# A gated unit on one core: the sums are masked by ScalarE in place of VectorE

## Chip, cores and metric

The kernel runs on one core of a Trainium2 chip. The metric is the device time of one execution in microseconds (us), taken as the median of several runs.

## What is computed

A graph network on 50,000 nodes and 50,000 edges, with 128 features a node. Four layers follow each other: a relational convolution pair, an attention layer, a pair of gated units, and a convolution whose weight is evolved by a gated cell. The change is in the second of the two gated units:

```python
def _dmpnn_layer(x, src, dst, edge_attr, W_msg, Wih, Whh, bih, bhh):
    msg = jnp.concatenate([x[src], edge_attr], axis=-1) @ W_msg.T
    agg = jax.ops.segment_sum(msg, dst, num_segments=n_nodes)
    return _gru_cell(agg, x, Wih, Whh, bih, bhh)

def _gru_cell(m, h, Wih, Whh, bih, bhh):
    gi = m @ Wih.T + bih
    gh = h @ Whh.T + bhh
    i_r, i_z, i_n = jnp.split(gi, 3, axis=-1)
    h_r, h_z, h_n = jnp.split(gh, 3, axis=-1)
    r = jax.nn.sigmoid(i_r + h_r)
    z = jax.nn.sigmoid(i_z + h_z)
    n = jnp.tanh(i_n + r * h_n)
    return (1.0 - z) * n + z * h
```

The message product is linear, so the kernel sums the gathered rows of a destination first and multiplies the sums by the message weight afterwards.

## The kernel before

The work is a row of passes, one after the other, with a barrier between them: sorting the edges, two convolutions, edge scores, softmax, attention, the evolved weight, two gated units (`first_unit`, `second_unit`), the last convolution (`evolved`) and the order of the output. Edges and nodes lie in slots, 128 partitions by 400 columns. A batch is four columns (`B`), that is 512 rows of 128 features; a pass has 100 batches and one closing batch of one column (`at.fix`), which holds the rows whose run of edges crosses from one partition to the next. Four buffers of each kind go round (`SLOTS`); `agg` and `s_t` have two.

Edges are sorted by destination and one slot of an edge is also one slot of a node. `running_sums` (L339) adds four gathered columns one after the other on VectorE; a flag in `record` (`SAME`) starts the sum anew at a new destination. The sum of a destination is complete in its last slot only. The mask multiplies each column of sums by the flag `END`, so that it leaves the complete sums and zeros elsewhere (`aggregate`, L2693). The masked rows, `agg`, go to TensorE, which transposes them into `s_ps` (`turn`, L2637); ScalarE copies them to `s_t` (`copy_sums`, L2660).

From there, per batch: two products make the message (`message`, L2296), ScalarE copies it (`copy_m`, L2304), six products make the gates (`gates`, L2316 to L2324, in the order reset, reset, update, update, new_h, new_i), ScalarE applies the two sigmoids (`squash`, L2335), VectorE two steps (`gated`, L2344 and L2348), ScalarE the tanh (`candidate`, L2354), VectorE mixes old and new (`mix`, L2363 to L2367), TensorE transposes back (`turn_out`, L2371), VectorE adds the residual `x` (`add_x`, L2705) and takes moments (`stats`, L215 to L229), GpSimd takes the root (L243), VectorE makes the shift (L252, L255), and ScalarE normalizes with relu (`relu`, L262).

Every engine has one queue that it works through in order. The function `batches` writes it out: for each iteration b, each stage in the order listed, for batch b minus its lag. In the second unit the orders are:

- TensorE: tails and `turn` (lag 0), `message` (1), `turn_out` (5), `gates` (2)
- ScalarE: `copy_sums` (0), `copy_m` (1), `candidate` (3), `relu` (8), `squash` (2)
- VectorE: sums (0), `aggregate` (0), `add_x` (6), `mix` (4), `stats` (6), `gated` (3), the shift (7)
- GpSimd: gathers (0), root (9); SyncE: the store of the sums (2), loads and stores

The second number of a stage that has one, 1, means that it also runs for the closing batch. `Carry` stores every batch of sums to memory, fetches the rows at the ends of the partitions' runs (L382), and adds the tails, a product with `carries` (L392), on VectorE (L398); the closing batch is masked from that.

The attention pass masks its sums on ScalarE (`take_ends`, L2105).

Of the kernel before, what the change touches and what calls it, by code (L numbers as in the profile page):

```python
# [11 lines left out]
B = 4  # L12
SLOTS = 4
# [8 lines left out]
ALU = mybir.AluOpType  # L22
ACT = mybir.ActivationFunctionType
# [9 lines left out]
SAME, END, HEAVY, FIELDS = 8, 9, 10, 12  # L33
# [63 lines left out]
def batches(turns, *stages):  # L97

    stages = [(*stage, 0)[:3] for stage in stages]
    for b in range(SLOTS * turns + max(lag + more for _, lag, more in stages)):
        for stage, lag, more in stages:
            if 0 <= b - lag < SLOTS * turns + more:
                stage(At((b - lag) // SLOTS, (b - lag) % SLOTS))
# [2448 lines left out]
def second_unit(nc, g, h_table, h_t_table, edges_t, w_msg_t, w_ih_t, w_hh_t, b_ih, b_hh, sums_table, x_table, new_x, scaled):  # L2554
# [3 lines left out]
    with Pass(nc, "unit_b") as w:  # L2558
        cell = Cell(w, g, w_ih_t, w_hh_t, b_ih, b_hh, 1)
        msg_x, msg_e = w.sb("msg_x", [P, D]), w.sb("msg_e", [EDGE_DIM, D])  # L2560
        rows, sums, agg = w.slots("rows", [P, B, D]), w.slots("sums", [P, B, D]), w.slots("agg", [P, B, D], n=2)
# [9 lines left out]
        act_t = w.steps("act_t", "s_t")  # L2571
        pe_t, pe_o = w.steps("pe_t", "s"), w.steps("pe_o", "out")
        dve_s = w.steps("dve_s", *SUMS)
        dve_a = w.steps("dve_a", *[f"agg{j}" for j in range(B)])
        dve_x = w.steps("dve_x", "new")
        carry = Carry(w, g, D, sums, sums_table, dve_s)
        with nc.Block(no_gpsimd_drain=True) as block:

            @block.sync
            def _(sp):  # L2580
                sp.dma_start(msg_x[:, :], w_msg_t[0:D, :]).then_inc(loaded, 16)
                sp.dma_start(msg_e[:, :], w_msg_t[D:D + EDGE_DIM, :]).then_inc(loaded, 16)
                cell.load(sp)

                def load_t(at):
                    if at.has(SLOTS):
                        sp.wait_ge(*cell.pe_m.after(at.back(SLOTS), "m"))
                    sp.dma_start(e_t[at.s][:, 0:at.n, :].rearrange("f b p -> f (b p)"), batch_of(edges_t, at)).then_inc(*got_e.did(at))
                    if at.has(SLOTS):
                        sp.wait_ge(*cell.pe_g.after(at.back(SLOTS), "new_i"))  # L2590
                        sp.wait_ge(*cell.dve_o.after(at.back(SLOTS), "apart"))
                    sp.dma_start(cell.h_t[at.s][:, 0:at.n, :].rearrange("f b p -> f (b p)"), batch_of(h_t_table, at)).then_inc(*got_h.did(at))

                def load_x(at):
                    if at.has(SLOTS):
                        sp.wait_ge(*dve_x.after(at.back(SLOTS), "new"))
                    sp.dma_start(x[at.s][:, :, :], columns_of(x_table, T)[:, at.columns(), :]).then_inc(*got_x.did(at))

                def store_x(at):
                    sp.wait_ge(*dve_x.after(at, "new"))  # L2600
                    sp.dma_start(columns_of(new_x, T)[:, at.columns(), :], new[at.s][:, :, :]).then_inc(*stored_x.did(at))

                def store(at):
                    sp.wait_ge(*norm.applied.after(at, "rows"))
                    sp.dma_start(columns_of(scaled, T)[:, at.columns(), :], out[at.s][:, :, :]).then_inc(*stored.did(at))
                batches(g.turns, (lambda at: carry.store(sp, at), 2), (load_t, 1, 1), (load_x, 3), (store_x, 8), (store, 10))
# [18 lines left out]
            @block.tensor  # L2625
            def _(pe):
                def tails(at):
                    if at.fix:
                        pe.wait_ge(*act_t.after(at.back(1), "s_t"))
                        carry.sum_tails(pe, s_ps[1][:, 0, :])  # L2630

                def turn(at):
                    pe.wait_ge(*dve_a.after(at, f"agg{at.last}"))
                    if at.has(2):
                        pe.wait_ge(*act_t.after(at.back(2), "s_t"))
                    for j in range(at.n):
                        last = pe.transpose(s_ps[at.s % 2][:, j, :], agg[at.s][:, j, :], g.ident[:, :])  # L2637
                    last.then_inc(*pe_t.did("s"))

                def message(at):  # L2640
                    pe.wait_ge(loaded, 2 * 16)
                    pe.wait_ge(*act_t.after(at, "s_t"))
                    pe.wait_ge(*got_e.after(at))
                    cell.message(pe, at, (msg_x[:, :], s_t), (msg_e[:, :], e_t))

                def turn_out(at):
                    pe.wait_ge(*cell.dve_o.after(at, "out"))
                    if at.has(1):
                        pe.wait_ge(*dve_x.after(at.back(1), "new"))
                    cell.turn_out(pe, at, x_ps).then_inc(*pe_o.did("out"))  # L2650
                batches(g.turns, (tails, 0, 1), (turn, 0, 1), (message, 1, 1), (turn_out, 5, 1),
                        (lambda at: cell.gates(pe, at, lambda a: [got_h.after(a)]), 2, 1))

            @block.scalar
            def _(act):
                def copy_sums(at):
                    act.wait_ge(*pe_t.after(at, "s"))
                    if at.has(2):
                        act.wait_ge(*cell.pe_m.after(at.back(2), "m"))
                    act.copy(s_t[at.s][:, 0:at.n, :], s_ps[at.s % 2][:, 0:at.n, :]).then_inc(*act_t.did("s_t"))  # L2660

                def relu(at):
                    if at.has(SLOTS):
                        act.wait_ge(*stored.after(at.back(SLOTS)))
                    norm.apply(act, at, out[at.s], new[at.s], ACT.Relu)
                batches(g.turns, (copy_sums, 0, 1), (lambda at: cell.copy_m(act, at), 1, 1),
                        (lambda at: cell.candidate(act, at), 3, 1), (relu, 8, 1), (lambda at: cell.squash(act, at), 2, 1))

            @block.vector
            def _(dve):  # L2670
                cell.add_biases(dve)
                norm.prepare(dve)
                dve.memset(sums[SLOTS - 1][:, B - 1, :], 0.0).then_inc(cleared, 1)
                dve.wait_ge(cleared, 1)

                def add_up(at):
                    dve.wait_ge(*gathered.after(at))
                    if at.has(SLOTS):
                        dve.wait_ge(*carry.stored.after(at.back(SLOTS)))
                    running_sums(dve, g, at, sums, lambda j: rows[at.s][:, j, :], dve_s.did, dve_s.after)  # L2680

                def aggregate(at):
                    if at.fix:
                        carry.add(dve, s_ps[1][:, 0, :])
                    if at.has(2):
                        dve.wait_ge(*pe_t.after(at.back(2), "s"))
                    for j in range(at.n):
                        if at.fix:
                            total = carry.total[:, :]
                        else:  # L2690
                            total = sums[at.s][:, j, :]
                            dve.wait_ge(*dve_s.after(at, f"sum{j}"))
                        dve.tensor_scalar(agg[at.s][:, j, :], total, at.field(g, j, END), None, ALU.mult).then_inc(*dve_a.did(f"agg{j}"))  # L2693

                def add_x(at):
                    dve.wait_ge(*pe_o.after(at, "out"))
                    if at.fix:
                        dve.wait_ge(got_fix, 16)
                    else:
                        dve.wait_ge(*got_x.after(at))  # L2700
                    if at.has(SLOTS):
                        dve.wait_ge(*stored_x.after(at.back(SLOTS)))
                        dve.wait_ge(*norm.applied.after(at.back(SLOTS), "rows"))
                    old = x_fix[:, :].unsqueeze(1) if at.fix else x[at.s][:, :, :]
                    dve.tensor_tensor(new[at.s][:, 0:at.n, :], x_ps[:, 0:at.n, :], old, ALU.add).then_inc(*dve_x.did("new"))  # L2705

                def stats(at):
                    dve.wait_ge(*dve_x.after(at, "new"))
                    norm.take_moments(dve, at, new[at.s])
                batches(g.turns, (add_up, 0), (aggregate, 0, 1), (add_x, 6, 1),  # L2710
                        (lambda at: cell.mix(dve, at, lambda a: [pe_o.after(a.back(SLOTS), "out")]
                                             if a.has(SLOTS) else []), 4, 1),
                        (stats, 6, 1), (lambda at: cell.gated(dve, at), 3, 1), (lambda at: norm.make_shift(dve, at), 7, 1))
# [269 lines left out]
```

## Time and profile before

| | us |
|---|---|
| median of 3 runs | 8387.31 |
| lowest and highest run | 8378.71, 8390.86 |
| the profiled execution | 8376.74 |
| its span in the profile | 8375.0 |
| the second gated unit in it | about 6477 to 7317 |

The profile is one execution. Its engines are PE (TensorE's matmuls), PEld (its weight loads), DVE (VectorE), ACT (ScalarE), POOL (GpSimd) and SP (SyncE, the DMA queue). Times in rows are us from the start of the span unless marked ns. The ends of matmuls are modelled. One fp32 matmul leaves two records.

### The profile page before, as it was taken

How to read it: one execution, taken by the hardware profiler on the slowest of the kernel's cores; microseconds unless marked ns; L12 is line 12 of the kernel's file. 1: busy time of each engine (PE TensorE's matmuls, PEld its weight loads, DVE VectorE, ACT ScalarE, POOL GpSimd, SP SyncE). 2: the span in 40 equal slices, each digit the busy share in tenths (PEclk: the TensorE clock that was granted, in tenths of full speed). 3: DMA queues.
4: the chain of work that ended last, by engine and by line, in shares of the span. 5: the costliest groups of instructions: out<-in, count | busy, mean ns of one | idle time of the engine just before them, and what ended most of it. 6: DMA issues, size and time to landing. Idle time of an engine off the chain costs nothing. (4 is left out here: it accounts for less than half of the span.)

```text
span 8375.0 us, 115169 instructions
## 1 busy us (share of the span) xinstructions
PE 6238.6 (74%) x26815; PEld 3956.5 (47%) x26815; DVE 6355.8 (76%) x23157; ACT 4095.9 (49%) x10545; POOL 5358.3 (64%) x5157
## 2 busy tenths in 40 slices
PE   4466666579999799998663678769998999866300
PEld 1133333258888677776442455535554444334200
DVE  9988888568888899997657799956665999877400
ACT  0055444357777455554331688845554555544200
POOL 0078888768888566654773688754443666477677
PEclk9888888789999999999555899989999999978655
DMA  0033333445555344444663555546665666577533
GB/s 12 14 104 110 110 110 110 97 105 155 157 159 151 126 165 161 159 167 167 198 200 92 161 188 190 185 143 192 190 191 162 201 208 210 189 243 249 173 105 104
DMA packets 1057200, 1280.47 MB, mean 153 GB/s; under 512 B 275001, under 2 KB 639890, under 8 KB 1056402
## 3 DMA queue, kind: packets, MB, share of 16 engines
q1 hardware_dynamic: 927570, 992.83, 36.9%
q0 software_dynamic: 128960, 280.28, 11.4%
q8 instruction: 229, 3.75, 0.2%
q14 instruction: 441, 3.61, 0.1%
HBM read 600.21 MB, written 672.43 MB: 152 GB/s over the span
## 5 line engine op out<-in xcount | busy, mean ns | idle before, releaser
L353 POOL DMA_INDIRECT unit_a_rows<-h,src_of_edge x400 | 389.2, 973 | 463.3 <-DVE unit_a_sums L339 358.9
L929 PE MATMUL sort_at_ps<-sort_free,sort_hi_t 128*128 128x400 f32 x800 | 432.5, 629 | 231.9 <-DVE sort_place L856 231.6
L1137 PE MATMUL second_y_ps<-second_weights,second_rows_t 128*128 128x256 f32 x2400 | 589.1, 382 | 17.7 <-DVE second_messages L1180 17.6
L1180 DVE SCALAR_TENSOR_TENSOR second_messages<-second_y_ps,record,second_messages 128x128 f32<-128x128 f32 x2000 | 542.4, 341 | 43.1 <-PE second_y_ps L1137 42.5
L1137 PEld LDWEIGHTS second_y_ps<-second_weights,second_rows_t 128*128 128x128 f32 x2400 | 456.6, 191 | 89.3 <-DVE second_messages L1180 26.6
L353 POOL DMA_INDIRECT unit_b_rows<-unit,src_of_edge x400 | 408.9, 1022 | 115.4 <-issue 114.2
L1685 POOL DMA_INDIRECT scores_kv<-keys_values,src_of_edge x400 | 403.0, 1007 | 121.9 <-issue 103.3
L353 POOL DMA_INDIRECT evolved_rows<-scaled,src_of_edge x400 | 400.4, 1001 | 122.0 <-issue 116.2
L353 POOL DMA_INDIRECT first_rows<-z_by_node,src_of_edge x400 | 398.8, 997 | 111.4 <-issue 110.6
L547 POOL DMA_INDIRECT embedded<-sort_out,slot_of_node x400 | 396.0, 990 | 110.3 <-issue 107.7
L943 POOL DMA_INDIRECT records<-sort_row,sort_place_i x400 | 385.1, 963 | 121.5 <-issue 91.3
L353 POOL DMA_INDIRECT second_rows<-z,src_of_edge x400 | 387.1, 968 | 113.5 <-issue 110.7
L353 POOL DMA_INDIRECT by_number_rows<-by_slot,slot_of_node x400 | 378.3, 946 | 124.5 <-issue 118.6
L1267 PE MATMUL first_scaled_ps<-first_weights,first_rows_t 128*128 128x256 f32 x1600 | 419.3, 385 | 6.1 <-ACT first_aside L1301 5.9
L1279 PE MATMUL first_y_ps<-first_weights,first_rows_t 128*128 128x256 f32 x1600 | 412.9, 381 | 3.7 <-DVE first_messages L1323 3.4
L1323 DVE SCALAR_TENSOR_TENSOR first_messages<-first_y_ps,record,first_messages 128x128 f32<-128x128 f32 x1200 | 336.3, 342 | 52.8 <-PE first_y_ps L1279 52.6
L1301 ACT ACTIVATE first_aside<-first_scaled_ps,record 128x128 f32<-128x128 f32 x1200 | 349.8, 388 | 40.1 <-PE first_scaled_ps L1267 40.1
L262 ACT ACTIVATE sort_h<-sort_rows,sort_first_shift,sort_first_scale 128x128 f32<-128x128 f32 x400 | 164.7, 482 | 372.6 <-DVE sort_first_shift L255 372.6
L1279 PEld LDWEIGHTS first_y_ps<-first_weights,first_rows_t 128*128 128x128 f32 x1600 | 304.9, 191 | 47.3 <-DVE first_messages L1323 5.7
L929 PEld LDWEIGHTS sort_at_ps<-sort_free,sort_hi_t 128*128 128x128 f32 x800 | 161.7, 229 | 320.0 <-DVE sort_free L874 302.5
L1105 POOL TENSOR_TENSOR second_messages<-second_messages,second_aside 128x512 f32<-128x512 f32 x100 | 126.6, 1266 | 289.5 <-DVE second_messages L1180 289.2
L1267 PEld LDWEIGHTS first_scaled_ps<-first_weights,first_rows_t 128*128 128x128 f32 x1600 | 290.2, 191 | 42.5 <-issue 7.7
(535 smaller groups left out, 20092.3 us busy)
## 6 DMA issues: line engine op xcount, KB each, us to landing
x_h<-second_x_h SPq DMA_DIRECT2D x100, 512.0 KB, 4.8
keys_values<-second_kv SPq DMA_DIRECT2D x100, 512.0 KB, 5.5
sums_wide<-unit_a_sums SPq DMA_DIRECT2D x100, 384.0 KB, 2.4
z_by_node<-sort_out SPq DMA_DIRECT2D x100, 258.0 KB, 3.8
sort_rows<-in_x SPq DMA_DIRECT2D x100, 256.0 KB, 2.9
first_own<-embedded SPq DMA_DIRECT2D x100, 256.0 KB, 3.3
sums_a<-first_sums SPq DMA_DIRECT2D x100, 256.0 KB
first_old<-embedded SPq DMA_DIRECT2D x100, 256.0 KB, 4.9
```

Source lines behind the costliest of these rows:

```text
L262: last = act.activation(out[:, j, :], rows[:, j, :], function, bias=self.shift[at.s][:, j:j + 1], scale=self.scale[at.s][:, j:j + 1])
L353: pool.indirect_dma_start(out=slots[at.s][:, j, 0:width], out_offset=None, in_=table[:, :], in_offset=bass.IndirectOffsetOnAxis(ap=numbers ...
L547: pool.indirect_dma_start(out=by_slot[:, :], out_offset=bass.IndirectOffsetOnAxis(ap=g.pos[:, column:column + 1], axis=0), in_=out(at)[:, ...
L929: pe.matmul(at_ps[j % 2][:, :], hi_t[at.s][:, j, :], free[j % 2][:, :], start=True, stop=False)
L943: pool.indirect_dma_start(out=records[:, :], out_offset=bass.IndirectOffsetOnAxis(ap=place_i[at.s][:, j:j + 1], axis=0), in_=row[at.s][:, ...
L1137: last = pe.matmul(self.y_ps[h][:, k, :, :], self.rows_t[at.s][:, c + k, :], self.weights[:, a:b, :], start=True, stop=True, skip_group_ch ...
L1180: dve.scalar_tensor_tensor(message, self.y_ps[h][:, k, rel - a, :], at.field(self.g, j, rel), so_far, ALU.mult, ALU.add).then_inc(*self.dv ...
L1267: last = pe.matmul(self.scaled_ps[h][:, k, :, :], self.rows_t[at.s][:, c + k, :], self.weights[:, 2 * h:2 * h + 2, :], start=True, stop=Tr ...
L1279: last = pe.matmul(self.y_ps[h][:, k, :, :], self.rows_t[at.s][:, c + k, :], self.weights[:, a:b, :], start=True, stop=True, skip_group_ch ...
L1301: last = act.activation(out[at.s][:, c + k, :], self.scaled_ps[rel // 2][:, k, rel % 2, :], ACT.Copy, scale=at.field(self.g, c + k, rel))
L1323: dve.scalar_tensor_tensor(message, self.y_ps[h][:, k, rel - a, :], at.field(self.g, j, rel), so_far, ALU.mult, ALU.add).then_inc(*self.dv ...
L1685: pool.indirect_dma_start(out=kv[at.s][:, j, :], out_offset=None, in_=kv_table[:, :], in_offset=bass.IndirectOffsetOnAxis(ap=g.src[:, colu ...
```

## The change

ScalarE gets a new first stage, `aggregate`, which masks the four columns of a batch with a Copy activation whose scale is the flag; it signals once a batch. VectorE's `aggregate` does nothing for the 100 ordinary batches and masks the closing one. TensorE's `turn` waits for ScalarE's semaphore, or for VectorE's in the closing batch. The running sums also wait until ScalarE has masked the batch that used the same buffer before.

```diff
-        dve_a = w.steps("dve_a", *[f"agg{j}" for j in range(B)])
+        act_a, dve_a = w.steps("act_a", "agg"), w.sem("split_agg")
...
                 def turn(at):
-                    pe.wait_ge(*dve_a.after(at, f"agg{at.last}"))
+                    if at.fix:
+                        pe.wait_ge(dve_a, 1)
+                    else:
+                        pe.wait_ge(*act_a.after(at, "agg"))
...
             def _(act):
+                def aggregate(at):
+
+                    if at.has(2):
+                        act.wait_ge(*pe_t.after(at.back(2), "s"))
+                    for j in range(B):
+                        act.wait_ge(*dve_s.after(at, f"sum{j}"))
+                        last = act.activation(agg[at.s][:, j, :], sums[at.s][:, j, :], ACT.Copy, scale=at.field(g, j, END))
+                    last.then_inc(*act_a.did("agg"))
+
...
-                batches(g.turns, (copy_sums, 0, 1), (lambda at: cell.copy_m(act, at), 1, 1),
+                batches(g.turns, (aggregate, 0), (copy_sums, 0, 1), (lambda at: cell.copy_m(act, at), 1, 1),
                         (lambda at: cell.candidate(act, at), 3, 1), (relu, 8, 1), (lambda at: cell.squash(act, at), 2, 1))
...
                         dve.wait_ge(*carry.stored.after(at.back(SLOTS)))
+                        dve.wait_ge(*act_a.after(at.back(SLOTS), "agg"))
                     running_sums(dve, g, at, sums, lambda j: rows[at.s][:, j, :], dve_s.did, dve_s.after)
 
                 def aggregate(at):
                     if at.fix:
                         carry.add(dve, s_ps[1][:, 0, :])
-                    if at.has(2):
                         dve.wait_ge(*pe_t.after(at.back(2), "s"))
-                    for j in range(at.n):
-                        if at.fix:
-                            total = carry.total[:, :]
-                        else:
-                            total = sums[at.s][:, j, :]
-                            dve.wait_ge(*dve_s.after(at, f"sum{j}"))
-                        dve.tensor_scalar(agg[at.s][:, j, :], total, at.field(g, j, END), None, ALU.mult).then_inc(*dve_a.did(f"agg{j}"))
+                        dve.tensor_scalar(agg[at.s][:, 0, :], carry.total[:, :], at.field(g, 0, END), None,
+                                          ALU.mult).then_inc(dve_a, 1)
```

## Rows read from the trace of the kernel before

**Rows 1.** The page: busy us of each engine, share of the span, instructions.

```profile
PE 6238.6 (74%) x26815; PEld 3956.5 (47%) x26815; DVE 6355.8 (76%) x23157; ACT 4095.9 (49%) x10545; POOL 5358.3 (64%) x5157
```

**Rows 2.** Windows: length, busy time of each engine, clock, DMA share, GB/s.

```profile
6900.00:7100.00 200.00, 200.00 (x593) 90.32 (x593) 189.12 (x616) 112.60 (x222) 125.62 (x123) 1.00 0.64 212
...
3000.00:3200.00 200.00, 189.36 (x878) 145.55 (x877) 189.43 (x734) 106.29 (x278) 126.15 (x109) 1.00 0.47 166
```

**Rows 3.** Timeline of TensorE, one batch: start us, us, instruction, idle before.

```profile
6907.03 0.60 PE L2637 MATMUL unit_b_s_ps<-ident,unit_b_agg 128*128 128x128 f32 x4
...
6912.54 1.02 PE L2317 MATMUL unit_b_update_ps<-unit_b_m_t,unit_b_w_ih 128*128 128x512 f32 x2
...
6914.69 0.14 PEld L2637 LDWEIGHTS unit_b_s_ps<-ident,unit_b_agg 128*128 128x128 f32 x1 [0.24 <-issue]
...
6915.12 0.60 PE L2637 MATMUL unit_b_s_ps<-ident,unit_b_agg 128*128 128x128 f32 x4
```

**Rows 4.** Timeline of VectorE, from the last `gated` step to the residual.

```profile
6901.88 0.69 DVE L2348 TENSOR_TENSOR unit_b_inner<-unit_b_new_i_ps,unit_b_inner 128x512 f32<-128x512 f32 x1
...
6902.78 1.51 DVE L339 SCALAR_TENSOR_TENSOR unit_b_sums<-unit_b_sums,record,unit_b_rows 128x128 f32<-128x128 f32 x4
6904.21 0.89 DVE L2693 TENSOR_SCALAR unit_b_agg<-unit_b_sums,record 128x128 f32<-128x128 f32 x4
6905.02 0.68 DVE L2705 TENSOR_TENSOR unit_b_new<-unit_b_x_ps,unit_b_x 128x512 f32<-128x512 f32 x1
```

**Rows 5.** Waits from 6480 to 7285 us (two), and from 7110 (last).

```profile
DVE unit_b_sums L339 <- DMA unit_b_rows<-unit,src_of_edge: 8.2, 3, 2.8
...
PEld unit_b_s_ps L2637 <- DVE unit_b_agg L2693: 25.2, 32, 4.3
...
PEld unit_b_s_ps L2637 <- DVE unit_b_agg L2693: 13.2, 20, 0.9
```

**Rows 6.** Timeline of TensorE: the transposes of batches 2 and 5.

```profile
6487.52 0.66 PE L2637 MATMUL unit_b_s_ps<-ident,unit_b_agg 128*128 128x128 f32 x4 [0.55 <-DVE unit_b_agg L2693]
...
6510.67 0.60 PE L2637 MATMUL unit_b_s_ps<-ident,unit_b_agg 128*128 128x128 f32 x4
```

**Rows 7.** Timeline of several engines: batch 99 and the closing batch.

```profile
7271.20 0.87 DVE L2693 TENSOR_SCALAR unit_b_agg<-unit_b_sums,record 128x128 f32<-128x128 f32 x4
...
7272.19 0.60 PE L2637 MATMUL unit_b_s_ps<-ident,unit_b_agg 128*128 128x128 f32 x4
...
7275.34 0.42 SPq L373 DMA_DIRECT2D sums_narrow<-unit_b_sums  x1
...
7279.64 1.01 POOL L382 DMA_INDIRECT unit_b_carry_got<-sums_narrow,first_end  x1 [10.34 <-DMA sums_narrow<-unit_b_sums]
...
7282.14 0.29 DVE L398 TENSOR_TENSOR unit_b_carry_total<-unit_b_s_ps,unit_b_carry_got 128x128 f32<-128x128 f32 x1 [4.23 <-DMA unit_b_carry_got<-sums_narrow,first_end]
7282.57 0.29 DVE L2693 TENSOR_SCALAR unit_b_agg<-unit_b_carry_total,record 128x128 f32<-128x128 f32 x1
...
7282.92 0.33 PE L2637 MATMUL unit_b_s_ps<-ident,unit_b_agg 128*128 128x128 f32 x1 [2.26 <-DVE unit_b_agg L2693]
```

**Rows 8.** Timeline of ScalarE in attention: a 128x512 activation and the masks behind it.

```profile
5441.82 0.69 ACT L2131 ACTIVATE attend_u_t<-attend_u_ps,attend_b 128x512 f32<-128x512 f32 x1 [0.79 <-issue]
5442.40 1.27 ACT L2105 ACTIVATE attend_ends<-attend_sums,record 128x128 f32<-128x128 f32 x4
```

**Rows 9.** Timeline of ScalarE in the second unit, the end of a turn.

```profile
6911.34 1.63 ACT L262 ACTIVATE unit_b_out<-unit_b_new,unit_b_norm_shift,unit_b_norm_scale 128x128 f32<-128x128 f32 x4
6912.87 0.67 ACT L2335 ACTIVATE unit_b_reset<-unit_b_reset_ps,unit_b_both_b 128x512 f32<-128x512 f32 x1
6913.60 0.69 ACT L2335 ACTIVATE unit_b_update<-unit_b_update_ps,unit_b_both_b 128x512 f32<-128x512 f32 x1
```

**Rows 10.** Timeline of ScalarE in the emptying, two instructions that nothing holds.

```profile
7291.22 0.67 ACT L2335 ACTIVATE unit_b_update<-unit_b_update_ps,unit_b_both_b 128x512 f32<-128x512 f32 x1
7291.78 0.25 ACT L2304 COPY unit_b_m_t<-unit_b_m_ps 128x128 f32<-128x128 f32 x1
```

## Prediction

> **What bounds the kernel now.** I read the busy shares of the whole span first: VectorE 76%, TensorE 74%, ScalarE 49% [rows 1]. They are means over a dozen passes and decide nothing here, so next comes a window in the middle of the pass that the change touches, the second gated unit (6477 to 7317 us). There TensorE is busy all of the time at a granted clock of 1.00 (the 2.4 GHz level), VectorE 95%, ScalarE 56% [rows 2]. Two engines look full, and the time lines separate them.
>
> TensorE's line shows one batch: four transposes of `agg` begin at 6907.03, the products follow, and the next transposes begin at 6915.12 [rows 3]. That is 8.09 us without a hole. VectorE's line for the same stretch has no hole either: sums, masks, adds, one behind the other [rows 4], and what it waited for most in the pass is 8.2 us of gathers in the filling [rows 5]. How fast does it go alone? Its masks stand at 6904.21 and, 45 batches on, at 7271.20, so 8.16 us a batch; TensorE's transposes for the same batches stand at 6907.03 and 7272.19, 8.11 us [rows 3, 4, 7]. VectorE is the slower by a trifle, falls behind, and eats up its lead: of the 32 weight loads that waited for `agg`, 20 lie after 7110 us [rows 5]. So TensorE sets the pace for some 80 batches, VectorE for the last 20. Those cost little: from the transposes of batch 2 (6487.52) to those of batch 99 (7272.19) it is 784.67 us. The first three of these intervals, in which TensorE has no transposes back yet, take 23.15 us (to 6510.67) [rows 6, 7]; 94 of 8.09 us are 760.5; the excess is 1.0 us.
>
> This is the first conclusion: relieving VectorE can give back hardly more than 1 us in the steady part, because TensorE has no hole to close.
>
> **What the change removes and adds.** Removed: four masks a batch on VectorE, from 6904.21 to the next instruction at 6905.02, 0.81 us [rows 4]. That takes it from 8.16 to 7.35 us a batch, below TensorE's 8.09, which then covers it. Added: four Copy activations with a scale on ScalarE, first in its turn. This pass has none like them, but attention has the same instruction, 128x128 from the sums with the END field as scale: four in a row take 1.27 us from first start to last end, right behind a 128x512 activation [rows 8]. ScalarE's busy time goes from 4.5 (56% of 8.09) to 5.8 us a batch, so its throughput is no limit. No DMA is added or moved; SP's and POOL's programs are the same.
>
> What matters is the place. In front of the masks of batch b+1 stands `squash` of batch b-2, the last stage of ScalarE's turn b, and its second activation waits for the update gate, the fourth of six gate products in TensorE's iteration b. Queued behind the masks are ScalarE's copies of that turn; queued behind the transposes that wait for them is TensorE's whole next iteration. So I follow this loop, from the start of TensorE's transposes:
>
> - to the start of the update activation: 6907.03 to 6913.60, 6.57 us. TensorE sets it: the update products end at 6913.56 (6912.54 + 1.02), while the activation before, from 6912.87, would hand over at 6913.43 [rows 3, 9].
> - update activation to first mask: 0.56 us, the distance of the next start when nothing holds it (7291.22 to 7291.78) [rows 10].
> - four masks: 1.27 us [rows 8].
> - end of the last mask to TensorE: 0.06 us, as from VectorE's mask at the end of the pass (7282.57 + 0.29) to the transpose at 7282.92 [rows 7].
> - a weight load that nothing hides: 0.06 us, since that transpose took 0.33 us, where a usual one takes 0.27 (four start 0.11 apart and are over 0.60 after the first start). Today the load starts at 6914.69, 0.43 us ahead, under the last gate product [rows 3].
>
> Sum: 6.57 + 0.56 + 1.27 + 0.06 + 0.06 = 8.52 us, against 8.09. Behind the update gate TensorE has only two products left, 1.72 us (three starts take the 2.58 us from 6912.54 to 6915.12). The shortfall is 0.43 us in every batch, as a hole ahead of TensorE's transposes.
>
> Is the sum there when the mask wants it? The second add of `gated` can end only 0.9 us after TensorE's iteration (the last product's tail, then 0.69 us), the sums start 0.90 us after that add starts and take 1.5 us [rows 4]. So the sums of batch b+1 are done some 2.7 us into TensorE's iteration b, and the mask comes at 7.1 us: 4 us of slack. The new wait of the sums on the masks four batches back is long met.
>
> Bounds for the unseen parts. Low: a handover of 0.04 us (TensorE's 6913.56 to ScalarE's 6913.60) and a weight load at no cost give 8.44, so +0.35 us. High: the masks take what the four normalizing activations of this pass take, 1.63 us [rows 9], so +0.79 us. I take 8.52, because the attention row is the same instruction on tiles of the same size and kind.
>
> One rule bears on the high bound. The Trainium skill, "ScalarE: Activation LUTs", section "Rules for kernel authors", tells one to multiply on VectorE, and budgets about 0.3 us an activation plus 0.83 ns an element. By this page, an estimate, the masks would take 1.63 us and the change would cost some 74 us; the attention row says 1.27 us.
>
> Over the pass: the loop holds from the transposes of batch 2 to those of batch 99, 97 intervals (the gates start in iteration 2). 97 x 0.43 = 41.7 us. Minus the 1.0 us of today's VectorE-bound tail. Minus the end: today the closing batch comes 10.73 us after batch 99 (7272.19 to 7282.92), held by the carried sums, which SP stores at 7275.34, POOL fetches at 7279.64, and VectorE adds at 7282.14 [rows 7]. With VectorE some us ahead the store goes out earlier, and the batch waits for TensorE's iteration, the product of the tails and two small VectorE steps: 8.09 + 0.4 + 0.43 + 0.35 = 9.3 us, so 1.4 back. In the filling, one mask of about 0.4 us follows the last sum in place of four on VectorE (0.8): 0.4 back. Sum: 41.7 - 1.0 - 1.4 - 0.4 = +38.9 us.
>
> The granted clock stays: with a hole of 0.43 in 8.52 us TensorE is 95% busy, and the second convolution runs 94.7% busy at 1.00 [rows 2].
>
> The profiled execution took 8376.7 us (span 8375.0), the median of three runs is 8387.3, 10.6 above. The sum is a difference within one pass, so it is put on the median: 8387.3 + 38.9 = **8426 us**.
>
> **The rivals.** *A, the masks fit.* If update activation and masks are over within 8.09 - 6.57 - 0.12 = 1.40 us, TensorE never waits, and only 1.0 + 1.4 + 0.4 = 2.8 us come back: 8384 us. For it: ScalarE is idle for 44% of the pass. Against it: the rows make 1.83 us of this stretch, and the idle time lies earlier in the turn, where the order of its queue lets no mask in.
>
> *B, VectorE is the real bound* (the other side). The ends of matmuls are modelled, so a full TensorE could be an appearance; if VectorE's 8.16 us set the pace and the masks overlapped on ScalarE, a batch would fall to 7.35 us and the time by some 97 x 0.75 = 73 us, to 8314 us. It decides if TensorE's transposes can follow each other in less than 8.09 us. For it: VectorE's line without holes. Against it: three gate products in exactly 2.58 us, waits for VectorE in only 32 of 100 batches, and the loop of 8.52 us, which would stand in the way even then. The Trainium skill, "Perfetto Trace Analysis", section "Optimizing Scalar/DVE Operations", says that offloading to ScalarE may make sense when VectorE is saturated; by that rule B's time would come out.
>
> *C, dearer masks.* The high bound: 97 x 0.79 - 2.8 = +74 us, 8461 us. It needs masks that start 0.38 us apart, as the normalizing activations do.
>
> **How the numbers follow.** Less than 0.2% (17 us) either way can't be told from no change. Forecast 0.85, A 0.07, B 0.03, C 0.05. The forecast's own range: the low bound gives 97 x 0.35 - 2.8 = +31, and the shown runs scatter from 9 below to 4 above their median, so 8409 to 8435; widened for the handovers, which no row shows between these two engines, and half way towards A and C: 8403 to 8448. Slower 0.90, same 0.07, faster 0.03.
>
> **What the profile after would show.** Transposes of `agg` every 8.5 us, with TensorE idle some 0.4 us ahead of them and released by ScalarE's masks; TensorE 95% busy at a clock of 1.00; four masks in 1.27 us right behind the update activation; VectorE at about 80%, now waiting for the last gate product. The forecast is wrong if the starts stay 8.09 us apart (A), come closer (B), or the masks start 0.38 us apart (C).

## The result, and the profile after

The changed kernel takes 8433.9 us (median of 12 runs), the kernel before 8388.5 us (12 runs), so +45.4 us between the medians. The ratio is 1.0061, 95% interval 1.0032 to 1.0091: slower by 0.6%. The profiled execution has a span of 8424.1 us, against 8375.0, so +49.1 us. The forecast was 8426 us, +38.9. About a quarter of all executions, changed or not (5 of the 12 of the changed kernel, 2 of the 12 of the one before), are some 70 us longer than the others; that comes from another pass (last section), widens every interval, and is why the comparisons below rest first on the traces.

TensorE's time line in the middle of the pass (start us, us, instruction, idle before and what ended it):

```profile
6907.94 0.66 PE L2640 MATMUL unit_b_s_ps<-ident,unit_b_agg 128*128 128x128 f32 x4 [0.23 <-ACT unit_b_agg L2665]
...
6913.51 1.02 PE L2317 MATMUL unit_b_update_ps<-unit_b_m_t,unit_b_w_ih 128*128 128x512 f32 x2
...
6915.23 1.02 PE L2324 MATMUL unit_b_new_i_ps<-unit_b_m_t,unit_b_w_ih 128*128 128x512 f32 x2
6916.48 0.66 PE L2640 MATMUL unit_b_s_ps<-ident,unit_b_agg 128*128 128x128 f32 x4 [0.23 <-ACT unit_b_agg L2665]
```

The transposes stand 8.54 us apart where they stood 8.09 apart [rows 3], and each waits for ScalarE's masks. Two things should be read with care. The 0.23 us idle is not the whole hole: the end of the last product, 6916.25, is modelled with a tail under which the next instruction normally starts. The starts show all of it: from the last gate product to the transposes it is 1.25 us, against the 0.86 us that the product takes [rows 3 gives three such steps in 2.58]. And the four transposes take 0.66 us from first start to last end, not 0.60, as the first weight load is not hidden. 0.39 + 0.06 us are the 0.45 us between 8.54 and 8.09 (0.44 in the medians of the table below).

ScalarE's line shows who holds them:

```profile
6913.19 0.67 ACT L2335 ACTIVATE unit_b_reset<-unit_b_reset_ps,unit_b_both_b 128x512 f32<-128x512 f32 x1
6914.57 0.69 ACT L2335 ACTIVATE unit_b_update<-unit_b_update_ps,unit_b_both_b 128x512 f32<-128x512 f32 x1 [0.70 <-PE unit_b_update_ps L2317]
6915.15 1.27 ACT L2665 ACTIVATE unit_b_agg<-unit_b_sums,record 128x128 f32<-128x128 f32 x4
6917.17 0.59 ACT L2672 COPY unit_b_s_t<-unit_b_s_ps 128x512 f32<-128x512 f32 x1 [0.75 <-PE unit_b_s_ps L2640]
```

ScalarE is idle for 0.70 us ahead of the update activation, waiting for the update gate; the masks come straight behind it, end at 6916.42, and TensorE's load starts 0.05 us later. ScalarE has time to spare, at the wrong place of its turn.

The waits of the pass, 6480 to 7330 us (total us, times, longest), first PE, then PEld, then DVE:

```profile
PE unit_b_s_ps L2640 <- ACT unit_b_agg L2665: 44.4, 100, 16.7
...
PEld unit_b_s_ps L2640 <- ACT unit_b_agg L2665: 126.9, 100, 17.0
...
DVE unit_b_new L2712 <- PE unit_b_x_ps L2371: 76.5, 94, 1.2
```

All 100 batches wait for ScalarE, where 32 had waited for VectorE [rows 5]. VectorE now waits 0.8 us in nearly every batch, for the transposes back: it was relieved, and waits for the engine that it did not hold up. Its sums, which now also wait until ScalarE has masked the batch four before, have no wait for ScalarE in this stretch. The window 6900 to 7100 has TensorE at 97.4% at an unchanged clock, VectorE at 84%, ScalarE at 67%:

```profile
6900.00:7100.00 200.00, 194.81 (x565) 83.69 (x564) 167.30 (x491) 134.66 (x304) 120.88 (x119) 1.00 0.61 199
```

The closing batch, in the lines that answer to [rows 7]:

```profile
7326.07 0.66 PE L2640 MATMUL unit_b_s_ps<-ident,unit_b_agg 128*128 128x128 f32 x4 [0.23 <-ACT unit_b_agg L2665]
...
7328.77 1.01 POOL L382 DMA_INDIRECT unit_b_carry_got<-sums_narrow,first_end  x1 [11.11 <-DMA sums_narrow<-unit_b_sums]
...
7334.71 0.29 DVE L398 TENSOR_TENSOR unit_b_carry_total<-unit_b_s_ps,unit_b_carry_got 128x128 f32<-128x128 f32 x1 [7.80 <-PE unit_b_s_ps L392]
...
7335.38 0.33 PE L2640 MATMUL unit_b_s_ps<-ident,unit_b_agg 128*128 128x128 f32 x1 [0.78 <-DVE unit_b_agg L2699]
```

The fetch is 2.7 us behind batch 99 and not 7.5, VectorE waits for the product of the tails and no longer for the fetch, and the closing batch comes 9.31 us after batch 99 (10.73 before).

So the 49.1 us of the two spans divide like this: 6.2 us lie ahead of the first transposes (6483.69 against 6477.48), nearly all in passes which the change does not touch. In the pass, from batch 0 to 3: 23.97 us against 17.80, +6.2. From batch 3 to 99: 818.4 against 776.9, +41.5. Closing batch: -1.4. The rest, before the first transposes of the pass, in its emptying and in the two passes behind it, is -3.4. Inside the pass only the 6.2 us of the filling were not foreseen; what lies ahead of the pass and behind it is not a term of the forecast, and two traces of one kernel differ there too.

### The profile page after: what moved, and what is told of

It is laid out like the page before. It is cut to its first block and busy times, and to the rows that moved or that the text cites. A ratio compares the mean times of both kernels' runs of the same rounds, so it can differ in the third digit from the quotient of the medians.

```text
span 8424.1 us, 115265 instructions
## 1 busy us (share of the span) xinstructions
PE 6266.6 (74%) x26815; PEld 3956.3 (47%) x26815; DVE 6301.9 (75%) x22757; ACT 4216.6 (50%) x10945; POOL 5353.5 (64%) x5157
## 5 line engine op out<-in xcount | busy, mean ns | idle before, releaser
L1137 PE MATMUL second_y_ps<-second_weights,second_rows_t 128*128 128x256 f32 x2400 | 588.8, 382 | 17.7 <-DVE second_messages L1180 17.7
```

Source lines behind the costliest of these rows:

```text
L1137: last = pe.matmul(self.y_ps[h][:, k, :, :], self.rows_t[at.s][:, c + k, :], self.weights[:, a:b, :], start=True, stop=True, skip_group_ch ...
```

## The experiments

The theory: a loop from TensorE's transposes over the update gate, the update activation and the masks back to the transposes, 8.53 us long and closed by ScalarE's order alone. The rivals: the load of the masks costs wherever it stands; VectorE was the bound and its relief is worth something by itself.

Ratios are to the kernel before on the same chip (for the changed kernel, to the runs named above). The measure that separates the cases is the distance of the transposes of `agg` in each trace, median over batches 6 to 96; beside it the total from batch 3 to 99.

| run | us a batch | batch 3 to 99, us | ratio (95% interval) |
|---|---|---|---|
| before | 8.09 | 776.9 | |
| changed | 8.53 | 818.4 | 1.0061 (1.0032 to 1.0091) |
| ahead | 8.09 | 775.8 | 0.9995 (0.996 to 1.003) |
| by_column | 8.33 | 799.5 | 1.0026 (0.9989 to 1.0063) |
| two_two | 8.09 | 775.7 | 0.9994 (0.9957 to 1.003) |
| three_one | 8.26 | 792.2 | 1.0043 (1.0008 to 1.0078) |
| double | 9.70 | 930.4 | 1.021 (1.0154 to 1.0266) |
| no_mask | 8.09 | 775.8 | 0.9992 (0.9954 to 1.0031) |
| padded | 8.16 | 777.4 | 0.9981 (0.9949 to 1.0013) |
| padded_ahead | 7.75 | 742.6 | 0.9947 (0.9915 to 0.998) |
| both_padded | 7.75 | 742.6 | 0.9906 (0.989 to 0.9923) |
| before_again | 8.09 | 777.5 | one execution, 8457.5 us |
| after_again | 8.53 | 818.3 | one execution, 8487.2 us |

**ahead: the same masks, another place.**

```diff
-                batches(g.turns, (aggregate, 0), (copy_sums, 0, 1), (lambda at: cell.copy_m(act, at), 1, 1),
-                        (lambda at: cell.candidate(act, at), 3, 1), (relu, 8, 1), (lambda at: cell.squash(act, at), 2, 1))
+                batches(g.turns, (copy_sums, 1, 1), (lambda at: cell.copy_m(act, at), 2, 1),
+                        (lambda at: cell.candidate(act, at), 4, 1), (relu, 9, 1), (aggregate, 0), (lambda at: cell.squash(act, at), 3, 1))
```

> The same four masks on ScalarE, but taken ahead: every other stage of ScalarE comes one batch later, and the masks stand between relu and squash, in front of the wait for the update gate. Theory of the loop (update gate, update activation, masks, transposes): the masks end some 6.6 us after the start of TensorE's transposes, well before the next ones, so the transposes follow each other in 8.09 us again, the closing batch still comes 9.3 us after batch 99, and the time is that of the kernel before or up to 3 us less (ratio 0.9995 to 1.0005). Rival, the load itself: 1.3 us of work more on ScalarE, or slower masks, cost whatever their place; then the starts stay 8.53 us apart and the time 40 to 50 us above before (ratio about 1.005). Rival B (VectorE was the bound): starts come closer than 8.09 us, down to 7.4, and the time falls by up to 70 us (ratio 0.992).

The distance is 8.09 us. ScalarE's line in this run:

```profile
6951.05 1.26 ACT L2665 ACTIVATE unit_b_agg<-unit_b_sums,record 128x128 f32<-128x128 f32 x4
6952.22 0.67 ACT L2335 ACTIVATE unit_b_reset<-unit_b_reset_ps,unit_b_both_b 128x512 f32<-128x512 f32 x1
6952.79 0.67 ACT L2335 ACTIVATE unit_b_update<-unit_b_update_ps,unit_b_both_b 128x512 f32<-128x512 f32 x1
6954.57 0.58 ACT L2672 COPY unit_b_s_t<-unit_b_s_ps 128x512 f32<-128x512 f32 x1 [1.12 <-PE unit_b_s_ps L2640]
```

The masks end at 6952.31, and TensorE's transposes start at 6953.94, without an idle entry. The masks fill the time that ScalarE had waited for the gates. Same load, same instructions, no loss: the first rival falls. The relief of VectorE is in this run too, and all that it gives from batch 3 to 99 is 1.2 us (1.7 against the second trace of the kernel before).

**by_column: each transpose waits for its own mask.**

```diff
-                    last.then_inc(*act_a.did("agg"))
+                        act.activation(...).then_inc(*act_a.did(f"agg{j}"))
...
                     for j in range(at.n):
+                        if not at.fix:
+                            pe.wait_ge(*act_a.after(at, f"agg{j}"))
```

> The changed kernel, but each mask signals by itself and each transpose waits for its own column only. Theory of the loop: only the last transpose still stands behind the last mask; from its start to the update activation it is 6.57 - 3 x 0.11 = 6.24 us, so a batch takes 6.24 + 0.58 + 1.27 + 0.12 = 8.21 us, +0.12 over before, and the time is 9 to 15 us above before (ratio about 1.0014), two thirds of the loss gone though the work of every engine is the same. Rival, the load itself: nothing changes, 8.53 us a batch, ratio 1.005.

It is 8.33 us: 0.20 of the 0.44 us, just under half of the loss, is gone with no engine's work changed, where the forecast was two thirds; 0.24 us is left, 0.12 more than forecast. The line of TensorE and its loads tell why.

```profile
6908.38 0.72 PE L2640 MATMUL unit_b_s_ps<-ident,unit_b_agg 128*128 128x128 f32 x4
6908.98 1.10 PE L2296 MATMUL unit_b_m_ps<-unit_b_s_t,unit_b_msg_x 128*128 128x512 f32 x2
```

The masks of this batch run from 6907.45 to 6908.72. The product behind the transposes takes 1.10 us from first start to last end instead of 1.02: its own weight load stands behind the held one and starts only 0.03 us ahead of it (6908.95), where the same load in the kernel before starts 0.11 us ahead (6907.36 and 6907.47). That is 0.08 us; the other 0.04 are not located, since the rows put the four transposes in one. I had counted one bare load and there are two.

**two_two, three_one, double: the dose.**

```diff
-                    for j in range(B):
+                    for j in range(2):
```

This is ScalarE's part of two_two. In three_one it is `range(3)`; in both, VectorE masks the remaining columns and TensorE waits for both engines. In double ScalarE takes all four, each twice, the first of each pair into a spare tile.

> Masks of columns 0 and 1 on ScalarE, first in its turn, columns 2 and 3 on VectorE; TensorE waits for both. Theory of the loop: 6.57 + 0.58 + 0.68 + 0.12 = 7.95 us is less than TensorE's own 8.09, so a batch takes 8.09 us and the time is that of before or up to 3 us less (ratio 0.9995 to 1.0005). Rival, the load in proportion: half of the loss, 8.31 us a batch and +21 us (ratio 1.0025). Rival B: VectorE's 8.16 falls by 0.4 to 7.75 us a batch, -35 us (ratio 0.996).

> Three masks on ScalarE, first in its turn, the fourth on VectorE. Theory of the loop: one start of 0.29 us less, 8.53 - 0.29 = 8.24 us a batch, 0.15 over TensorE's 8.09, so 12 to 15 us above before (ratio 1.0015). With four masks at 8.53, two at 8.09 and eight at 9.70 this makes a line with a knee: 0.29 us a mask above 2.5 masks, nothing below. Rival (three fit, as two did): 8.09 us.

> The changed kernel with every mask taken twice on ScalarE (the first of each pair into a spare tile that nobody reads). Theory of the loop: four more starts at 0.29 us, so 8.53 + 1.17 = 9.70 us a batch, all of it on the path; 97 x 1.61 = 156 us above before (ratio 1.018 to 1.019). Rival (ScalarE's idle time of a third of the pass takes part of it in): less than 9.4 us a batch, ratio below 1.015.

Two masks 8.09, three 8.26, four 8.53, eight 9.70. From four to eight it is 1.17 us, four starts of 0.29; from three to four 0.27; from two to three it bends, at TensorE's own 8.09. A load that cost wherever it stood would have made a line through all points. ScalarE's line in two_two, with masks over 0.25 us before the transposes start at 6954.43:

```profile
6952.92 0.69 ACT L2335 ACTIVATE unit_b_update<-unit_b_update_ps,unit_b_both_b 128x512 f32<-128x512 f32 x1 [0.70 <-PE unit_b_update_ps L2317]
6953.50 0.68 ACT L2664 ACTIVATE unit_b_agg<-unit_b_sums,record 128x128 f32<-128x128 f32 x2
```

**no_mask and padded: each of the two full engines alone.** In no_mask TensorE transposes the sums themselves; the masks of the 100 batches are left out, so it prices the relief and is no version of the kernel. In padded only TensorE gets shorter: the edge half of the message product has 64 rows of weights, and its loads are not hidden as those of 128 rows are.

```diff
-        msg_x, msg_e = w.sb("msg_x", [P, D]), w.sb("msg_e", [EDGE_DIM, D])
+        msg_x, msg_e = w.sb("msg_x", [P, D]), w.sb("msg_e", [P, D])
...
-        s_t, e_t = w.slots("s_t", [P, B, D], n=2), w.slots("e_t", [EDGE_DIM, B, D])
+        s_t, e_t = w.slots("s_t", [P, B, D], n=2), w.slots("e_t", [P, B, D])
...
+                dve.memset(msg_e[EDGE_DIM:P, :], 0.0).then_inc(cleared, 1)
+                for tile in e_t:
+                    dve.memset(tile[EDGE_DIM:P, :, :], 0.0).then_inc(cleared, 1)
```

> The masks of the 100 ordinary batches are left out altogether, so the rows that go into the message product are unmasked running sums; TensorE transposes the sums themselves. VectorE has 0.81 us a batch less than before and ScalarE nothing more. This prices the relief of VectorE alone. Theory: TensorE is the bound, 8.09 us a batch, the time 2 to 4 us under before (ratio 0.9996). Rival B, VectorE is the bound: 7.4 us a batch, 70 us under before (ratio 0.992).

> The kernel before with one change for TensorE alone: the edge half of the message product (64 rows of weights and of e_t) is padded with zero rows to 128, so that its weight loads should hide under the product before, as those of the other products do. TensorE's own time would fall from 8.09 towards 8 x 0.86 + 2 x 0.43 = 7.74 us a batch. VectorE still masks and needs 8.16. Theory (two engines nearly tied): VectorE sets the pace from the start, the transposes come 8.15 us apart, and the time stays within 3 us of before (ratio 0.9997 to 1.0003). Rival (VectorE follows TensorE and has air): 7.74 us a batch, 34 us less (ratio 0.996).

Relief of VectorE alone: 8.09 us, 1.2 us less from batch 3 to 99. Relief of TensorE alone: 8.16 us in the median, which is VectorE's rate, and the total is 777.4 us, within the 776.9 and 777.5 of the two traces of the kernel before. The intervals show the handing over: the first twelve after the filling are 7.75 us, TensorE's new rate, until VectorE's lead is used up; behind them they are 8.1 to 8.5. In padded TensorE now shows holes, and VectorE is the one that never waits for another engine. Window 6900 to 7100, and TensorE's waits from 6700 to 7300:

```profile
6900.00:7100.00 200.00, 194.91 (x589) 91.69 (x588) 189.03 (x613) 107.79 (x218) 123.06 (x122) 1.00 0.64 210
```

```profile
PE unit_b_s_ps L2637 <- DVE unit_b_agg L2697: 13.4, 60, 0.6
```

**padded_ahead and both_padded: both engines.** The masks on ScalarE, ahead of `squash`, and the padding; in both_padded the first gated unit is padded as well.

> The same padding, with the masks on ScalarE ahead of squash (as in the run ahead). VectorE needs 7.35 us a batch, TensorE 7.74. Theory: only now is the relief of VectorE worth something; transposes 7.74 us apart, 96 x 0.35 = 34 us less than before (ratio 0.996), 77 us less than the change as made. Rival (ScalarE's longer turn closes a loop of its own: relu, masks and both sigmoids one behind the other end later than VectorE wants the reset gate): starts 7.9 us or more apart, and less than 20 us gained.

> As padded_ahead, and the edge half of the message product padded to 128 rows in the first gated unit too, where TensorE is busy all the time and VectorE 68%. Theory: each of the two passes is 0.35 us a batch shorter, in the first unit with nothing else changed; some 68 us less than before in all (ratio 0.992). Rival (in the first unit the weight loads behind the edge product wait for something else): only the 34 us of the second unit (ratio 0.996).

Either edit alone gives 1 to 2 us at most in the steady part; together they give 34 us there, 7.75 us a batch. TensorE's line of padded_ahead has the message halves and the transposes in even steps:

```profile
6954.85 0.60 PE L2640 MATMUL unit_b_s_ps<-ident,unit_b_agg 128*128 128x128 f32 x4
6955.29 1.02 PE L2296 MATMUL unit_b_m_ps<-unit_b_s_t,unit_b_msg_x 128*128 128x512 f32 x2
6956.15 1.02 PE L2296 MATMUL unit_b_m_ps<-unit_b_e_t,unit_b_msg_e 128*128 128x512 f32 x2
6957.01 0.60 PE L2371 MATMUL unit_b_x_ps<-ident,unit_b_out_t 128*128 128x128 f32 x4
6957.45 1.02 PE L2316 MATMUL unit_b_reset_ps<-unit_b_h_t,unit_b_w_hh 128*128 128x512 f32 x2
```

With both units padded the kernel takes 8313.8 us (median of 6) against 8390.1, a ratio of 0.9906: 0.9% faster than the kernel before, 76 us where 68 were forecast. In the first unit the transposes stand 8.62 us apart (6102.28 to 6110.90) instead of 8.97 (6105.62 to 6114.59 in the trace of before), the same 0.35 us. Over a hundred batches in each of the two passes that is 69 of the 76 us; the rest is not located.

**before_again and after_again: the filling.**

> The kernel before once more, for the filling of the pass. In its first trace the transposes of batch 3 came 17.8 us after those of batch 0, with TensorE's clock at 1.00 from batch 2 on; in the changed kernel 24.0 us, with the clock at 0.50 until batch 3. If that belongs to the change, this trace shows 17.8 again; if it is the scatter of the first gathers and of the moment at which the clock rises, it can show up to 24.

> The changed kernel once more, for the same question: 24 us if it belongs to the change, between 18 and 24 if it is scatter. The steady part must repeat: 8.53 us a batch.

From batch 0 to batch 3 the kernel before took 23.3 us this time, not 17.8, and the changed one 23.6. The traces of the other runs lie between 17.7 (padded) and 24.3 (by_column). So the kernel before alone scatters by 5.5 us here, and the 6.2 us of the first comparison can't be put down to the change. The windows of before_again show the same sign as the slow filling of the changed kernel: the granted clock stays at 0.50, the 1.2 GHz level, over batches that the first trace of the kernel before had run at 1.00. The window from some 12 to 18 us behind the first transposes of the pass, first in the trace of before, then in before_again, and there also the window behind it:

```profile
6489.00:6495.00 6.00, 6.00 (x15) 2.60 (x15) 2.50 (x9) 1.96 (x3) 4.49 (x5) 1.00 0.68 218
...
6566.00:6572.00 6.00, 5.96 (x10) 2.44 (x11) 2.25 (x8) 1.17 (x2) 4.55 (x5) 0.50 0.85 262
6572.00:6578.00 6.00, 6.00 (x15) 2.61 (x14) 0.81 (x2) 1.37 (x2) 4.47 (x6) 0.82 0.23 59
```

All 13 traces agree on this. Where the 128x512 products drop from 1.9 to 1.0 us within 10 to 12 us of the first transposes, batches 0 to 3 take 17.7 to 18.8 us; where they drop after 14 to 15 us, 20.0 to 20.7; after 17 to 22 us, 22.8 to 24.3. What sets that moment was not tried. It came late in both traces of the changed kernel and in one of the two of the kernel before, so it stays open whether the change makes it late more often.

The steady part of after_again repeats: 8.53 us, 818.3 us.

## Why the prediction was right

Point by point, by its own steps:

- The bounds. TensorE and VectorE nearly tied, TensorE the faster by a trifle: shown. With TensorE shortened VectorE runs at 8.16 us, the value read from [rows 4, 7]; with VectorE shortened TensorE runs at 8.09. "Hardly more than 1 us" was 1.2 us, in ahead, two_two and no_mask alike.
- The loop. Forecast 6.57 + 0.56 + 1.27 + 0.06 + 0.06 = 8.52, measured 8.53. The parts: 6.63 from the transposes to the update activation with its bare load (6907.94 to 6914.57), 0.58 to the first mask, 1.27, and 0.06 to the transposes (6916.42 to 6916.48). The 0.56 was 0.02 short: it was read with a 128x128 copy as the next instruction, and attention's own rows, with a mask there, 5441.82 to 5442.40 [rows 8], would have given the 0.58. That the loop is the cause, and not the load or slower masks, is shown by ahead, by_column and the dose.
- The steady part: 41.7 - 1.0 = 40.7 us forecast from batch 2 on, 41.5 us measured from batch 3 on.
- The closing batch: 9.3 us forecast, 9.31 measured.
- The start of the pass, 0.4 us back: 0.4 in the trace, from the first activity of the pass to the transposes of batch 0. The filling behind it was the term that I took as fixed. In the profiled pair it cost 6.2 us, and in a second pair 0.2 (23.6 against 23.3): a scatter of some 6 us that the range should have named, in which a small part of the change may hide. Without it the terms of the pass add up to 41.5 - 1.4 - 0.4 = +39.7 us in the traces, against +38.9 forecast and +45.4 between the medians; the difference of some 6 us is not located.
- The clock stayed at 1.00 with 97.4% busy; the forecast said 95, because it took the whole hole as idle and not the part that the modelled ends leave visible.
- One sign was read wrong: VectorE was to wait for the last gate product, with about 80% busy. It has 84%, and waits for the transposes back, 76.5 us in 94 waits, and for the last gate product 0.5 us in one. Nothing in the sum hung on it.
- The range. Its ends can't all be redone from the terms: 8426 and the 4 us of scatter give 8430, not 8435, and half way from 8409 towards A's 8384 is 8397, not 8403. The measured 8433.9 lies inside it either way, but with some luck: the range has no room for the two rhythms of the last section, and one more execution of the changed kernel in the longer one would have put its median at some 8462 us, above the upper end.
- The rule of the Trainium skill ("ScalarE: Activation LUTs", "Rules for kernel authors"), by which 1.63 us for four masks and so 0.79 us a batch was estimated, does not hold as a price of their starts: four take 1.27 us here, and eight cost 4 x 0.29 more. Its advice to multiply on VectorE would have been right for this place in the queue only; in ahead ScalarE does it at no cost. The other rule of the Trainium skill, from "Perfetto Trace Analysis", "Optimizing Scalar/DVE Operations", that offloading a saturated VectorE may make sense, came true where TensorE had been shortened as well (padded_ahead) and nowhere else.

Rival A needed masks within 1.40 us of the update activation; two_two, at 0.58 + 0.68 = 1.26, is below this point and pays nothing, three_one, at 0.58 + 0.97 = 1.55, is above it and pays 0.17 us. Rival B fell with no_mask. C fell with the trace.

## What to carry to other kernels

A busy share tells whether an engine has room in a turn, not where; before work is moved to a less loaded engine, find what stands ahead of its new place in that queue, and whether the consumer stands ahead of that again. If so, add up the loop and compare it with the present period: the same four instructions cost 0.44 us a batch behind `squash` and nothing ahead of it. And where two engines are nearly tied, relief of either alone shows next to nothing; judge such an edit together with one for the other engine.

## What was unexpected of the hardware

Weights of 64 rows: their load behind a product of 128 rows, and the load of 128 rows behind them, were not hidden, and filling up with zeros to 128 rows gave 0.35 us a batch in each of two passes, though the product gets twice the rows. In the trace of before the first load of the edge half starts together with its product, at 6908.42; in padded_ahead it starts at 6955.73, 0.42 us ahead of it. In the trace of before the edge product starts 0.95 us after the first half and the transposes back 1.05 us after it, against 0.86 and 0.86 in padded_ahead.

The same program has two rhythms in a pass that nothing here touches. In the first convolution VectorE's sums of one batch stand 10.1 us apart in the first trace of before (2108.36, 2118.47) and 10.8 in before_again (2104.22, 2115.04), for nearly the whole pass; TensorE is at 100% in the one and 97.6% in the other, at the same clock:

```profile
2000.00:2200.00 200.00, 200.00 (x1012) 161.41 (x1011) 163.60 (x674) 153.72 (x475) 174.68 (x159) 1.00 0.52 158
```

```profile
2000.00:2200.00 200.00, 195.28 (x946) 149.52 (x946) 182.54 (x628) 143.88 (x440) 160.96 (x149) 1.00 0.49 150
```

From the first batch's sums to the last batch's it is 992.7 us against 1063.7, so 71 us, more than the change under study. The two traces of the changed kernel show the same two values, and of all 13 traces eight have the short rhythm and five the long one (padded, padded_ahead, both_padded, before_again, after_again). The rhythms part in the fourth and fifth batch, while the pass fills; what decides between them was not tried.
